# Graph and FFN kernel, second sweep: row turn and gate logits from one matmul, relation product and norm moved

**Trace summary.** How to read it: one execution, slowest core, us unless ns; L and a number is a source line. 1 busy time by engine, 2 the same in 40 slices (tenths; PEclk the granted TensorE clock), 3 DMA queues, 4 the chain that set the end, 5 groups by cost and what they waited for, 6 DMA issues and landing times.

```text
span 1393.0 us, 27768 instructions
## 1 busy us (share of the span) xinstructions
PE 1209.6 (87%) x8404; PEld 1056.9 (76%) x8404; DVE 593.0 (43%) x2316; ACT 358.8 (26%) x979; POOL 864.5 (62%) x908
## 2 busy tenths in 40 slices
PE   4367889989988988968989999999999999569996
PEld 4245677767776777757978999999999989468886
DVE  6334565555555555441233434344344343322221
ACT  8001222222222323430012222222222224312221
POOL 2677777777777774027777777777777770014442
PEclk9568998999999999975679999999999999869998
DMA  7422222222222221223334444444444441475552
GB/s 253 129 53 52 54 57 67 65 59 66 67 68 57 68 67 46 81 87 103 99 87 135 125 139 132 133 147 123 138 147 123 139 129 64 156 261 184 184 183 87
DMA packets 94029, 153.66 MB, mean 110 GB/s; under 512 B 33377, under 2 KB 64556, under 8 KB 93840
## 3 DMA queue, kind: packets, MB, share of 16 engines
q0 software_dynamic: 37504, 102.29, 25.3%
q1 hardware_dynamic: 56464, 50.61, 11.4%
HBM read 123.66 MB, written 28.77 MB: 109 GB/s over the span
## 4 chain that ended last, share of the span: by engine, by line
PE 42%; POOL 27%; issue 14%; DMA 8%; DVE 4%; ACT 1%; DVEq 0%; POOLq 0%; ACTq 0%
POOL work L519 16%; POOL region L519 10%; PE ps L1757 8%; DMA region<-h_table,src_now 5%; PE ps L553 4%; PE ps L1367 4%; PE ps L852 3%; PE ps L1370 3%; PE ps L926 3%; PE ps L1743 2%; PE ps L546 2%; DMA work<-g_table,src_now 2%; PE ps L1312 2%; PE ps L1334 1%; PE ps L1391 1%
## 5 line engine op out<-in xcount | busy, mean ns | idle before, releaser
L519 POOL DMA_INDIRECT region<-h_table,src_now x392 | 393.1, 1003 | 188.6 <-issue 188.3
L519 POOL DMA_INDIRECT work<-g_table,src_now x392 | 383.8, 979 | 121.5 <-issue 121.2
L553 PE MATMUL ps<-region 128*128 128x48 f32 x1568 | 224.2, 291 | 24.6 <-DMA region<-h_table,src_now 17.8
L553 PEld LDWEIGHTS ps<-region 128*128 128x128 f32 x1568 | 209.7, 209 | 37.3 <-DMA region<-h_table,src_now 28.5
L546 PE MATMUL ps<-work 128*128 128x128 f32 x784 | 148.1, 313 | 97.5 <-DMA work<-g_table,src_now 70.0
L546 PEld LDWEIGHTS ps<-work 128*128 128x128 f32 x784 | 110.0, 202 | 134.3 <-DMA work<-g_table,src_now 84.8
L649 DVE TENSOR_TENSOR region<-region,ps 128x128 f32 x392 | 112.7, 287 | 201.4 <-PE ps L546 141.8
L1757 PE MATMUL ps<-region,work 128*128 x512 | 116.5, 381 | 0.0
L852 PE MATMUL ps<-work 128*128 128x256 f32 x400 | 110.3, 425 | 2.5 <-ACT work L990 2.5
L655 DVE TENSOR_TENSOR region<-region,ps 128x96 f32 x98 | 24.9, 254 | 199.6 <-PE ps L558 198.2
L1757 PEld LDWEIGHTS ps<-region,work 128*128 128x128 f32 x512 | 95.6, 192 | 11.8
(11 more groups left out here) (242 smaller groups left out, 1733.5 us busy)
## 6 DMA issues: line engine op xcount, KB each, us to landing
rows<-work SPq DMA_DIRECT2D x25, 512.0 KB
region<-in_Wd SPq DMA_DIRECT2D x8, 1024.0 KB, 12.1
work<-g_table,src_now POOLq DMA_INDIRECT x392, 2.5
region<-h_table,src_now POOLq DMA_INDIRECT x392, 2.8
work<-in_xT SPq DMA_DIRECT2D x5, 640.0 KB, 9.0
h_table<-work SPq DMA_DIRECT2D x25, 128.0 KB, 1.8
gh_table<-edges SPq DMA_DIRECT2D x25, 128.0 KB, 2.2
region<-gh_table SPq DMA_DIRECT2D x25, 128.0 KB
```

What stands on the lines that cost most here:

```text
L519: g.indirect_dma_start(self.ring[:, j, :], None, self.table, bass.IndirectOffsetOnAxis(ap=self.m.src_now[:, j:j + 1], axis=0)).then_inc(se ...
L553: pe.matmul(m.ps[:, k % 2, c * GWIN:(c + 1) * GWIN], self.ring[:, j, c * P:(c + 1) * P], m.hot1[:, j, :], start=(j % SG == 0), stop=(j % S ...
```

**Timings so far.**

| what | value |
|---|---|
| time, median of 3 | 1397.07 us (1390.98 to 1401.21) |
| the profiled execution | 1394.69 us, span 1393.0 us |
| mean granted TensorE clock, whole span | 0.914 |
| busy share of the span: TensorE matmul, GpSimd, VectorE, ScalarE | 87%, 62%, 43%, 26% |
| 800 to 1000 us, of each 100 us: TensorE matmul, GpSimd | 98.7 to 98.9 us, 76 us |
| granted clock, 800 to 1160 us | 1.00 |
| one turn, from one GpSimd power operation to the next | 21.27 us (starts at 896.70 and 917.97) |
| last gathers end, drain ends | about 1145 us, about 1205 us |
| longest waits of VectorE, 800 to 1000 us | 58.5 us in 36 waits at line 655, for TensorE's sums |

**Task.**

```python
x = x + L0_gnn(layernorm(x)); x = x + L0_ffn(layernorm(x))         # first sweep
# second sweep: 3125 nodes, 50000 edges sorted by dst, D = 256
h = layernorm(x)
red = segment_sum(h[src] + relvectors[type16], dst)                # 16 relations
x = x + gru_cell(red, h)                                           # gates r, z, n
# last layer
xn = layernorm(x)
H = gelu(xn @ W1 + b1)                                             # 256 -> 1024
probs = softmax(H @ Wg + bg)                                       # 8 experts
e = argmax(probs); x = x + probs[e] * (H @ Wd[e] + bd[e])          # one expert per node
```

**Modification.**

- The eight transposes and the eight Wg matmuls become eight matmuls with 136 columns each: block k of H is the stationary operand, and a tile that holds the identity (128 columns, written once by ScalarE) and the k-th slice of Wg (8 columns) streams. Each gives a turned part of the row and a partial logit; a reduction on VectorE adds the eight parts. The small matmul and its copy go away.
- The products land in banks 4 and 5 (three each, copied by ScalarE) and in what the sums leave free of bank 1 (two, copied by VectorE). A stored row has 1344 elements in place of 1280.
- The relation matmuls go from ahead of the first sums group to its middle, and TensorE's wait for the sums added in the turn before now stands ahead of that group.
- The root is computed on VectorE in 11 small operations after the one that adds EPS, and the normalisation follows it at once, ahead of the second addition of sums. GpSimd only gathers.

```diff
--- before.py
+++ after.py
@@ -59,7 +59,10 @@
 HID = 1024
 MH = HID // P
 TILES = (N + NE1 * (P - 1)) // P
-ROW = HID + D
+FLIP = P + NE1
+SPAN = MH * FLIP
+ROW = SPAN + D
+BACK = ((4, 0, 3, 0), (5, 0, 3, 3), (1, 3 * GWIN, 2, 6))
 RING = 4
 EPS = 1e-5
 assert EP * ET >= E and LASTG == PG // 2 and NIT == NB and GB * NG == NB and TILES % 8 == 0
@@ -176,7 +179,7 @@
     m.low, at = carve(work, at, NE0, NE0)
     assert at <= WORK and m.past_factors <= at - 2 * P - NE0 * NE0
 
-    m.hrow, at = carve(work, 0, MH, P)
+    m.hrow, at = carve(work, 0, MH, FLIP)
     small, at = work[:, at:at + 2600], at + 2600
     m.hn, at = carve(work, at, D)
     m.tT, at = carve(work, at, 2, P)
...
@@ -212,7 +214,8 @@
     m.dst1, at2 = carve(reg, at2, ET)
     m.type1, at2 = carve(reg, at2, ET)
     m.ghn, at2 = carve(reg, at2, 2, P)
-    m.lt, at2 = carve(reg, at2, P)
+    m.turn_gate, at2 = carve(reg, at2, MH, FLIP)
+    m.lsum, at2 = carve(reg, at2, NE1)
     flat, at2 = carve(reg[0:EP], at2, UNR * R16 // 2)
     m.hot_type = flat.bitcast(BF16).rearrange("p (t w) -> p t w", w=R16)
     flat, at2 = carve(reg[0:EP], at2, UNR * GWIN // 2)
@@ -736,7 +739,7 @@
     return [(m.wih, io["w_ihT"].rearrange("(c p) g -> p c g", p=P)),
             (m.whh, io["w_hhT"].rearrange("(c p) g -> p c g", p=P)[:, :, 0:2 * D]),
             (m.rel[0:R16, :], io["rel"]), (m.bih, io["b_ihT"]), (m.bhh, io["b_hhT"]),
-            (m.W1, io["W1"].rearrange("(c p) h -> p c h", p=P)), (m.Wg, io["Wg"].rearrange("(c p) e -> p c e", p=P)),
+            (m.W1, io["W1"].rearrange("(c p) h -> p c h", p=P)), (m.turn_gate[:, :, P:FLIP], io["Wg"].rearrange("(c p) e -> p c e", p=P)),
             (m.bg, io["bg"].rearrange("(o d) -> o d", o=1).broadcast_to([P, NE1])), (m.bf1, io["bf1T"])]
 
 
...
@@ -1252,6 +1255,7 @@
         sp.wait_ge(m.gh_stored, 16 * NB)
         s.walk_sync(sp)
         row_ready, used = Level(sp, "c_row_ready", 2), Level(sp, "c_used", 1)
+        late = Level(sp, "c_late", 1)
 
         def turn(i, stages):
             sweep, cell, logit = stages[0], stages[1], stages[-1]
@@ -1263,10 +1267,12 @@
                     used.up()
             if logit:
                 sp.wait_ge(rowed, row_ready.reg)
-                sp.dma_start(io["rows"][at(i - 5), 0:HID], m.hrow.rearrange("p k c -> p (k c)")).then_inc(stored, 16)
-                sp.dma_start(io["rows"][at(i - 5), HID:ROW], m.x[:, one(i - 5), :].rearrange("p o d -> p (o d)")
+                sp.wait_ge(rowed_late, late.reg)
+                sp.dma_start(io["rows"][at(i - 5), 0:SPAN], m.hrow.rearrange("p k c -> p (k c)")).then_inc(stored, 16)
+                sp.dma_start(io["rows"][at(i - 5), SPAN:ROW], m.x[:, one(i - 5), :].rearrange("p o d -> p (o d)")
                              ).then_inc(stored, 16)
                 row_ready.up(2)
+                late.up()
             if sweep and not last_sweep(i):
                 s.indices(sp, i + 1, halves=1 if isinstance(i, int) and i == NIT - 2 else 2)
         turns(sp, turn, 4, tail=2)
@@ -1275,43 +1281,44 @@
         s.start_gather(g)
         g.wait_ge(m.h_stored, 16 * NB)
         s.walk_gather(g)
-        has_var = Level(g, "c_has_var", 1)
 
         def turn(i, stages):
-            sweep, root = stages[0], stages[2]
+            sweep = stages[0]
             for p in range(2):
                 if p == 1 and last_sweep(i):
                     sweep = False
                 if sweep:
                     s.gather_start(g, p)
                     s.gather_rows(g, 2 * p)
-                if p == 1 and root:
-
-                    if isinstance(i, int) and i == NIT:
-                        g.wait_ge(s.summed, s.ring_free.reg)
-                    g.wait_ge(varied, has_var.reg)
-                    has_var.up()
-                    g.tensor_tensor(rstd, mv[:, 1:2], half_neg, ALU.pow).then_inc(rooted, 1)
                 if sweep:
                     s.gather_rows(g, 2 * p + 1)
-        turns(g, turn, 4, tail=1)
+        turns(g, turn, 0, tail=1)
+        g.wait_ge(s.summed, s.ring_free.reg)
+        g.tensor_tensor(m.past_ring[:, 1:2], m.half_neg[:, 0:1], m.half_neg[:, 0:1], ALU.mult)
 
     def tensor(pe):
         s.start_sums(pe)
         s.walk_sums(pe)
         pe.wait_ge(loaded, 16 * len(loads))
-        (covered, lread, red_in, rz_free, n_free, mixed, xread, hready, tready, hfree, gdone, ltready) = (
+        (covered, late, red_in, rz_free, n_free, mixed, xread, hready, tready, hfree, gdone) = (
             Level(pe, "c_" + n, k) for n, k in (
-                ("covered", 0), ("lread", 1), ("red_in", 3), ("rz_free", 1), ("n_free", 1), ("mixed", 3),
-                ("xread", 1), ("hready", 1), ("tready", 1), ("hfree", 1), ("gdone", 2), ("ltready", 1)))
+                ("covered", 0), ("late", 1), ("red_in", 3), ("rz_free", 1), ("n_free", 1), ("mixed", 3),
+                ("xread", 1), ("hready", 1), ("tready", 1), ("hfree", 1), ("gdone", 2)))
         covered.up(s.adds * (2 + PG * 2))
         s.count_walk(pe, covered)
 
-        def flip():
-            for k in range(MH):
-                t = pe.transpose(m.ps[:, HIDA + k // 4, k % 4 * P:(k % 4 + 1) * P], m.H0[:, k, :], m.ident[:, :])
-                if k % 4 == 3:
-                    t.then_inc(flipped, 1)
+        pe.wait_ge(named, 1)
+
+        def flip(sweep=False):
+            pe.wait_ge(gelued, gdone.reg)
+            gdone.up(2)
+            for bank, col, n, k in BACK:
+                if bank == 1 and sweep:
+                    pe.wait_ge(s.added, s.bank_free.reg)
+                for j in range(n):
+                    mm = pe.matmul(m.ps[:, bank, col + j * FLIP:col + (j + 1) * FLIP], m.H0[:, k + j, :],
+                                   m.turn_gate[:, k + j, :], start=True, stop=True)
+                mm.then_inc(flipped, 1)
 
         def turn(i, stages):
             sweep, cell, back, hid, logit = stages
@@ -1324,36 +1331,25 @@
             if hid:
                 pe.wait_ge(x_step, xread.reg)
                 xread.up(3)
-            if logit:
-                if not back and i > NIT + 3:
-                    pe.wait_ge(logit_read, lread.reg)
-                    lread.up()
-                pe.wait_ge(gelued, gdone.reg)
-                gdone.up(2)
-                for k in range(MH):
-                    mm = pe.matmul(m.ps[0:NE1, TURN, 2 * P:3 * P], m.Wg[:, k, :], m.H0[:, k, :],
-                                   start=(k == 0), stop=(k == MH - 1))
-                mm.then_inc(logit_task, 1)
-            if hid:
-                pe.wait_ge(evacuated, tready.reg)
-                tready.up()
-            if cell:
-                if sweep or i == NIT:
-                    pe.wait_ge(s.added, covered.reg)
-                    covered.up(s.adds * (LASTG if last_sweep(i) else PG))
-                for c in range(2):
-                    mm = pe.matmul(m.ps[:, REL, (2 + c) * P:(3 + c) * P], m.rel[0:R16, c * P:(c + 1) * P],
-                                   m.acc1[0:R16, 2, at(i - 2)], start=True, stop=True)
-                mm.then_inc(rel_task, 1)
+            if cell and (sweep or i == NIT):
+                pe.wait_ge(s.added, covered.reg)
+                covered.up(s.adds * (LASTG if last_sweep(i) else PG))
+
+            def related():
+                if hid:
+                    pe.wait_ge(evacuated, tready.reg)
+                    tready.up()
+                if cell:
+                    for c in range(2):
+                        mm = pe.matmul(m.ps[:, REL, (2 + c) * P:(3 + c) * P], m.rel[0:R16, c * P:(c + 1) * P],
+                                       m.acc1[0:R16, 2, at(i - 2)], start=True, stop=True)
+                    mm.then_inc(rel_task, 1)
+                if logit:
+                    flip(sweep)
             if sweep:
-                s.sums(pe, 0, flip if logit else None)
-            elif logit:
-                flip()
-            if logit:
-                pe.wait_ge(lt_done, ltready.reg)
-                ltready.up()
-                pe.matmul(m.ps[:, TURN, 3 * P:3 * P + NE1], m.lt[0:NE1, :], m.ident[0:NE1, 0:NE1],
-                          start=True, stop=True).then_inc(lb_task, 1)
+                s.sums(pe, 0, related)
+            else:
+                related()
             if cell:
                 pe.wait_ge(red, red_in.reg)
                 red_in.up()
@@ -1373,12 +1369,12 @@
             if back:
                 pe.wait_ge(mix_step, mixed.reg)
                 mixed.up(3)
-                if logit:
-                    pe.wait_ge(logit_read, lread.reg)
-                    lread.up()
                 for c in range(2):
                     t = pe.transpose(m.ps[:, TURN, c * P:(c + 1) * P], m.gn[:, c, :], m.ident[:, :])
                 t.then_inc(x_turned, 1)
+            if logit:
+                pe.wait_ge(rowed_late, late.reg)
+                late.up()
             if sweep:
                 s.sums(pe, 1)
             if hid:
@@ -1408,8 +1404,10 @@
         turns(pe, turn, 4, tail=1)
 
     def scalar(act):
```

(97 more changed lines are left out.)

**Estimate beforehand.** TensorE and GpSimd together were taken to bound a turn. Twenty sweep turns at 0.8 us less give 16 us and the drain 4 to 5 us, so -20 us: 1377 us, range 1366 to 1390.

**Effect.** Change in run time: +2.3%.

The changed kernel took 1430.49 us (median of 4, 1424.49 to 1432.66) against 1399.14 us for the kernel before in the same comparison: ratio 1.0227, 95% interval 1.0172 to 1.0282. It is slower by 2.3%, clear of noise; whether by more than 2% the interval leaves open. The profiled execution took 1432.66 us, with a span of 1430.9 us and a mean granted TensorE clock of 0.870 instead of 0.914.

The account below looks back on a forecast made before the run.

Parts of the forecast that it names:

- What TensorE saves in a turn: Full sweep turn: 3.34 us of matmuls go, eight 136-column matmuls add about 2.0 us, net -1.3 us.
- What GpSimd saves: Full sweep turn: without the power operation (0.86 us beyond 20.0 us of gathers), 16 gathers take about 20.2 to 20.5 us.
- The length of a turn: Second sweep: a full turn takes about 20.45 us instead of 21.27, 0.8 us less, 16 us over twenty turns.
- The head of a turn costs 0.4 us more for the bare wait, and all twenty turns run at full clock: Turn's head: TensorE's uncovered wait for the last added sums pays back about 0.4 us, leaving TensorE at about 20.4 us.
- VectorE's root fits into the 4.16 us it had idle: VectorE ahead of the third addition: 11 added operations take 3.2 us and fit barely into 4.16 us of idle.
- The rival named for the other side, a late VectorE: Small operations 0.1 to 0.2 us longer each, last addition 1 to 2 us later, about 1405 us; no separate chance.
- The drain gains 4 to 5 us: Drain of five turns: 1.3 us gained each, less about 2 us for the longer root, 4 to 5 us in all.

**Why the prediction was wrong.**

The forecast was 1377 us, faster by 20; the kernel took 1430.49 us against 1399.14. The main cause of the slowdown is TensorE's granted clock: in the changed kernel it falls from 2.4 to 1.2 GHz for a stretch in three of five turns (mean 0.88 between 800 and 1100 us, where the kernel before has 1.00), because the head of a turn lost its dense matmuls (those of 128 columns; the sums' have 48) and got a bare wait. With four matmuls more per turn put into that head, whose product is used by nothing, and everything else as in the change, the clock was 1.00, a full turn took 20.38 us and the kernel 1385.28 us: 45 us less than the changed kernel, by added work. The second cause is the drain, where the root on VectorE costs 14 us, some 5 us of them again by the low clock.

- **What TensorE saves in a turn** (3.34 us of logit, transpose and small matmuls for 2.0 us of 136-column ones): right. The new matmuls take 2.12 us at full clock.
- **What GpSimd saves** (the gap of the power operation, 0.86 us): right. Gathers start mostly 1.25 us apart in the whole turn. That the root had to leave GpSimd at all was not seen: with the root put back there the kernel took 1486.07 us, since the power operation waits for x of the turn, the gathers for the next turn wait behind it, and the change had put the relation and row matmuls between those rows and x. That loop took 21.27 us before and 25.0 us now, 1.9 us of it by the low clock. The sum did not need this, but it is why the two halves of the change belong together.
- **The length of a turn** (20.45 us): right for the turns that run at full clock, 20.28 us. There are two of them in five; the others take 23.51, 23.51 and 25.03 us, and the mean is 22.5 us.
- **The head of a turn costs 0.4 us more for the bare wait, and all twenty turns run at full clock: the step that failed.** The 0.4 us were right: TensorE idles 0.56 us, and a turn at full clock takes 20.28 us with the bare wait and 19.87 us with the wait covered. But every term was priced at full clock, and the loss of clock was put at nothing. The sums' matmuls have 48 columns, and the head of the turn had been the place where 1.91 us of logit matmuls broke a long row of them. The kernel with only the wait moved back behind half a sums group took 1387.1 us: about 40 us for one wait. Even there the clock fell in every second turn with no gap in TensorE's timeline, so the row of short matmuls has a part of its own. The kernel before with the same wait at its head idled 0.45 us a turn, with the dense matmuls right behind, and in its trace kept its clock in nearly all turns (1404.77 us). So in these runs the row of short matmuls is the condition, and the idle inside it makes the falls more frequent and longer. The turns that keep the clock have the same stream and the same 0.56 us of idle as those that lose it, so something else decides which turn is hit; no run here shows what. With six of the eight row matmuls moved to the head of the turn the kernel took 1377.78 us. That this is the forecast time is luck: against the kernel before, its sweep gave 25.5 us and its drain lost 7.3 us, where 16 us and a gain of 4 to 5 us were forecast. The page "TensorE: Matmul & The Clock Gate" of the Trainium skill describes a related case in its section "A second HAM failure mode: psum-queue depth-cycling": short idles between groups of matmuls that come often enough make the clock swing between its two levels. The changed kernel's trace agrees, with idles of 0.56 us, once a turn; the kernel with the wait moved back shows that such an idle is not needed close ahead of a fall.
- **VectorE's root fits into the 4.16 us it had idle**: right in the full turns. Its eleven operations take 3.70 us up to the norm where 3.2 were forecast, and VectorE still idles 0.66 us ahead of the last addition. The rival named for the other side, a late VectorE, was not what happened; the clock was not among the rivals at all.
- **The drain gains 4 to 5 us: wrong, in sign too.** The longer root was priced at 2 us for the whole drain. The last three intervals between additions to x, which lie in the drain, take 50.9 us instead of 36.8, and 36.4 us with the root back on GpSimd: 4.6 to 4.9 us in every turn. Without sums to hide it the root delays the norm and, through VectorE's order, the gates, ScalarE's tanh and the copy that TensorE waits for (waits of 4.69 us in one interval, against 1.53 us with the root on GpSimd), and behind these waits the clock falls, which makes the eight new matmuls 3.6 to 4.0 us long instead of 2.1 us.

Put together: without the falls of the clock the turns of the sweep would have given some 26 us (the 21 intervals between additions to x took 457.4 us before, 476.4 us in the changed kernel and 431.1 us with the four matmuls more), 17 us of them in the last 17 intervals (16 us were forecast for twenty turns) and 9 us in the first four, where the clock falls in both. The falls took 45 us in that stretch, the drain another 14 us, and 4.8 us between the two traces lie outside both and were not followed.

**What to carry to other kernels.**

Before work is taken out of TensorE's stream or moved in it, look at what lies on both sides: dense matmuls between stretches of short ones can be what holds the clock, as here, and a small wait at that place can cost far more than its length. Keep a wait behind work of the same engine that covers it, and put dense work at the seams; when a kernel gets slower with fewer instructions, read the granted clock by turn before anything else. Price a change to a software pipeline twice, once for the full turns and once for the drain, where nothing hides a longer chain.

**What was not expected of the hardware.**

- The clock fell with TensorE nearly always busy in the records: the longest idle in the full turns was 0.56 us, and in the kernel with the wait moved back the last one ended 16 us ahead of the fall at 915.0 us. A busy share of 98% (22.95 of 23.51 us) says nothing about the clock: 16 records of 48 columns take 1.81 us and 16 of 128 columns 1.84 us, so both look equally busy.
- The falls repeat in a fixed pattern, three turns in five with 23.51, 23.51 and 25.03 us, every second turn with 21.13 us where the wait is covered: a disturbance from outside would hardly do that.
- A chained operation on one element per partition takes VectorE 0.28 us from start to start with constants as scalars, 0.34 us with one scalar read from a tile and 0.40 us with two (3.98 us for the twelve).
